# Sharing out the closing work of a mixture-of-experts block: who mixes, who weights, who sums

**Trace summary.** One profiled execution on the slowest core, in us unless ns is written; L12 is line 12 of the kernel. 1 busy time (PEld: TensorE's weight loads), 2 busy tenths in 40 slices (PEclk: granted clock), 3 DMA queues, 4 the chain that ended last, 5 costly groups with the idle time before them and its releaser, 6 DMA issues.

```text
span 181.4 us, 4699 instructions
## 1 busy us (share of the span) xinstructions
PE 166.2 (92%) x1114; PEld 134.2 (74%) x1114; DVE 132.2 (73%) x485; ACT 123.9 (68%) x323; POOL 112.1 (62%) x160
## 2 busy tenths in 40 slices
PE   2999899999979798698998999999999999999992
PEld 1537575776837546477886998999999999998991
DVE  1776645675586757887986887787887878898773
ACT  6147778978337554766776887887888888878520
POOL 7266899996777667347874444455554444998400
PEclk9999999999999999999999999999999999999998
DMA  4996975999111124324313222112111224514353
GB/s 144 230 273 205 263 259 162 360 381 327 59 59 46 59 73 98 84 73 120 91 43 90 62 62 61 59 58 60 43 54 48 58 59 133 158 33 141 90 149 113
DMA packets 31264, 22.40 MB, mean 124 GB/s; under 512 B 3074, under 2 KB 30093, under 8 KB 31238
## 3 DMA queue, kind: packets, MB, share of 16 engines
q1 hardware_dynamic: 28326, 17.57, 33.6%
q0 software_dynamic: 2112, 4.14, 6.8%
q10 hardware_dynamic: 800, 0.39, 0.7%
HBM read 15.78 MB, written 6.53 MB: 123 GB/s over the span
## 4 chain that ended last, share of the span: by engine, by line
PE 76%; DVE 9%; POOL 4%; issue 4%; ACT 4%; DMA 1%; DVEq 0%; SPq 0%; POOLq 0%
PE psum L1539 9%; PE psum L1599 5%; PE psum L1404 5%; PE psum L1589 5%; PE psum L1601 5%; PE psum L1600 5%; PE psum L1299 5%; PE psum L1580 4%; PE psum L1300 4%; PE psum L1301 4%; PE psum L1339 4%; PE psum L1373 3%; PE psum L1310 3%; PE psum L1455 2%; PE psum L1555 2%
## 5 line engine op out<-in xcount | busy, mean ns | idle before, releaser
L604 POOL DMA_INDIRECT y_rows<-y,xg x34 | 38.8, 1142 | 32.7 <-ACT y L795 30.9
L574 POOL DMA_INDIRECT xs_rows<-rows,pos_i x32 | 31.0, 968 | 16.3 <-issue 8.5
L1063 DVE TENSOR_TENSOR ex<-psum,rec 128x512 f32<-128x512 f32 x39 | 27.0, 691 | 12.4 <-PE psum L1301 11.4
L1599 PE MATMUL psum<-rec,zt_hi 128*128 x78 | 25.5, 327 | 0.4 <-issue 0.4
L1539 PE MATMUL psum<-rec,st 128*128 x156 | 23.6, 275 | 0.0
L517 POOL TENSOR_TENSOR rec<-raw,rec 128x256 fp32r<-128x256 f32 x32 | 22.0, 724 | 2.4 <-ACT rec L683 2.4
L1600 PE MATMUL psum<-rec,zt_lo 128*128 x78 | 22.0, 282 | 0.0
L1601 PE MATMUL psum<-rec,zt_hi 128*128 x78 | 22.0, 282 | 0.0
L807 ACT ACTIVATE ht<-psum 128x256 f32<-128x256 f32 x39 | 15.0, 384 | 9.2 <-PE psum L1601 8.6
L1539 PEld LDWEIGHTS psum<-rec,st 128*128 128x128 f32 x156 | 20.6, 191 | 0.0
L1299 PE MATMUL psum<-rec,xt 128*128 x39 | 18.6, 476 | 1.2 <-DVE ex L1063 1.1
(11 more groups left out here) (237 smaller groups left out, 392.7 us busy)
## 6 DMA issues: line engine op xcount, KB each, us to landing
xg<-xs_rows SPq DMA_DIRECT2D x39, 65.0 KB, 1.9
raw<-in_L_ffn_w_dram SPq DMA_DIRECT2D x8, 256.0 KB, 4.7
raw<-in_L_ffn_wg_dram SPq DMA_DIRECT2D x4, 512.0 KB
rec<-in_L_ffn_b_dram SPq DMA_DIRECT2D x2, 1024.0 KB, 7.1
raw<-y_rows SPq DMA_DIRECT2D x3, 512.0 KB, 4.3
x<-in_L_attn_x_dram SPq DMA_DIRECT2D x4, 256.0 KB, 4.6
rec<-in_L_ffn_w_dram SPq DMA_DIRECT2D x2, 512.0 KB, 6.0
rec<-in_L_ffn_bg_dram SPq DMA_DIRECT2D x1, 1024.0 KB, 10.4
```

Of the source, the lines that this page charges most:

```text
L574: nc.gpsimd.indirect_dma_start(xs_rows, bass.IndirectOffsetOnAxis(pos_i[:, n:n + 1].bitcast(U32), axis=0), rows[:, b % 2, j, k], None).the ...
L604: nc.gpsimd.indirect_dma_start(y_rows, bass.IndirectOffsetOnAxis(xg[:, t % XR, AT_TO:AT_TO + 1].bitcast(U32), axis=0), y[:, t % YR], None, ...
L1063: vec.tensor_tensor(x12[:], psum[:, UP], b12, ALU.add).then_inc(m_x12, 1)
L1599: mm(acc, hi, w_hi, start=False, stop=False, skip_group_check=True)
```

**Timings so far.**

- median of three executions: 184.42 us (184.0 to 186.22)
- profiled execution, its own time: 183.09 us
- its span in the trace: 181.4 us
- busy: TensorE matmul, VectorE, ScalarE, GpSimd: 92%, 73%, 68%, 62% of the span
- chain that ended last, by engine: TensorE 76%, VectorE 9%, GpSimd 4%, ScalarE 4%
- granted TensorE clock, mean: 0.996

**Computes.**

```python
topv, topi = jax.lax.top_k(logits, TOPK)
probs = jax.nn.softmax(topv, axis=-1)
out = jnp.zeros_like(x)
for e in range(E):
    we = jnp.sum(probs * (topi == e), axis=-1)
    y = _expert_ffn(x, w1[e], b1[e], w2[e], b2[e], wg[e], bg[e], w3[e], b3[e])
    out = out + we[..., None] * y
...
x = x + gb * out
```

**Modification.** GpSimd mixes the third batch, after its last one-hot matrix. VectorE mixes the last batch's loaded pairs, where it mixed the third batch before, and it weights the rows of the last five tiles, with the probability and `gb` in one instruction, in place of ScalarE. TensorE's products of the loaded pairs are gone, and VectorE's closing work is one addition for each half.

```diff
 # SyncE: the store of the last batch's first half
-            sp.wait_ge(out_ready, B)
+            sp.wait_ge(out_ready, B - 1)
...
 # GpSimd, behind choose_tokens(DIRECT - 1)
+            pool.wait_ge(gb_loaded, 16)
+            pool.wait_ge(y_loaded[B - 2], 16)
+            pair = ysb[:, (B - 2) * J * K2:(B - 1) * J * K2].rearrange("p (j k) d -> p j k d", k=K2)
+            to, mine = mixed[:, B - 2], x[:, B - 2]
+            nc.gpsimd.tensor_tensor(to, pair[:, :, 0], pair[:, :, 1], ALU.add).then_inc(third_step, 1)
+            pool.wait_ge(third_step, 1)
+            nc.gpsimd.tensor_tensor(to, to, gb[:, B - 2].unsqueeze(1).to_broadcast([P, J, P]), ALU.mult) \
+                .then_inc(third_step, 1)
+            pool.wait_ge(third_step, 2)
+            nc.gpsimd.tensor_tensor(mine, to, mine, ALU.add).then_inc(third_mixed, 1)
...
 # ScalarE
             def weight(t):
+                if t >= SENT:
+                    return
...
             bias_g(NT - 1)
-            weight(NT - 4)
             st_take(NT - 2)
-            weight(NT - 3)
             silu(NT - 1)
             st_take(NT - 1)
-            weight(NT - 2)
-            weight(NT - 1)
-
-            act.wait_ge(out_ready, B - 1)
+
+            act.wait_ge(third_mixed, 1)
             nc.scalar.dma_start(out_v[:, B - 2], x[:, B - 2]).then_inc(out_stored, 16)
-            act.wait_ge(out_ready, B + 1)
+            act.wait_ge(out_ready, B)
...
 # VectorE, mix_step
                     dve.wait_ge(y_loaded[b], 16)
+                    if b == B - 1:
+                        dve.wait_ge(y_loaded[B], 16)
...
-                    if last == J:
+                    if last == J and b < B - 1:
                         ins.then_inc(out_ready, 1)
+                    if b == B - 1:
+                        done(ins)
...
 # VectorE, the last bias
-                    if t >= 2:
+                    if 2 <= t < SENT + 2:
                         dve.wait_ge(m_y, t - 1)
+                    if t >= SENT + 2:
+                        dve.wait_ge(direct_ready, t - 1 - SENT)
                     vec.tensor_tensor(y1[:, t % 2], psum[:, y_in(t), 0:P], b3, ALU.add).then_inc(m_y1, 1)
+                    if t >= SENT:
+
+                        dve.wait_ge(scattered[t % YR], 16 * (t // YR))
+                        dve.wait_ge(m_y1, t + 1)
+                        vec.scalar_tensor_tensor(out=y[:, t % YR], in0=y1[:, t % 2],
+                                                 scalar=xg[:, t % XR, AT_P:AT_P + 1], in1=gb[:, B - 1],
+                                                 op0=ALU.mult, op1=ALU.mult).then_inc(direct_ready, 1)
...
                     for n in range(3):
-                        mix_step(2, n, 0, J)
+                        mix_step(B - 1, n, 0, J)
 
             for h in range(2):
                 half = slice(h * HALF, h * HALF + HALF)
-                to, mine = mixed[:, B - 1, half], x[:, B - 1, half]
+                mine = x[:, B - 1, half]
                 dve.wait_ge(sum_ready, h + 1)
-                vec.tensor_tensor(to, psum[:, SUM[h], 0:HALF * P].rearrange("p (j d) -> p j d", j=HALF),
-                                  gb[:, B - 1].unsqueeze(1).to_broadcast([P, HALF, P]), ALU.mult) \
-                    .then_inc(gated_ready, 1)
-                dve.wait_ge(gated_ready, h + 1)
-                vec.tensor_tensor(mine, to, mine, ALU.add).then_inc(out_ready, 1)
+                vec.tensor_tensor(mine, psum[:, SUM[h], 0:HALF * P].rearrange("p (j d) -> p j d", j=HALF),
+                                  mine, ALU.add).then_inc(out_ready, 1)
...
 # TensorE, sum_rows
-                pe.wait_ge(m_y, t + 1)
+                pe.wait_ge(direct_ready, k + 1)
...
                     down(NT - 1)
-                    sum_pairs()
                     sum_rows(SENT + 3)
                     sum_rows(SENT + 4)
```

More of the change, by code:

```diff
@@ L306, in adaln_block @@
         y_loaded = [sem(f"y_loaded{n}") for n in range(B + 1)]
+        third_step = sem("third_step")
+        third_mixed = sem("third_mixed")
+        direct_ready = sem("direct_ready")
         out_ready = sem("out_ready")
@@ L313, in adaln_block @@
         sum_ready = sem("sum_ready")
-        gated_ready = sem("gated_ready")
         rec_all = rec[:, :, :].rearrange("p e n -> p (e n)")
@@ L1558, in sum_rows @@
                         ins.then_inc(sum_ready, 1)
[L1560 to L1567, removed]
             for i in range(NT + 3):
```

**After the run.** Slower: a run takes 2.3% more time than it did.

The changed kernel takes 189.0 us (median of six executions, 188.24 to 190.01) and the kernel before 184.55 us (six executions). The ratio is 1.0234, with a 95% interval from 1.0183 to 1.0284: it is slower, by some 4.4 us; whether by more than 2% the interval leaves open. Its profiled execution took 188.66 us with a span of 186.8 us, against 183.09 and 181.4 us before.

A forecast was written before the change was run, and what follows sets the result against it. TensorE was taken to bound the closing chain; of 2.5 us removed (1.73 us pair products, about 0.8 us VectorE steps), VectorE's queue left about 0.65 us, giving 183.8 us, 8 times in 10 between 182.6 and 185.0 us.

The forecast's parts named there:

- GpSimd's mix of the third batch is free: On GpSimd: starting at 169.9 us, three steps at twice 0.724 us end near 174.3 us, adding nothing to the time.
- The way to the other side: GpSimd and VectorE slow each other while both mix; VectorE's stretch of some 7 us grows by a fifth: 185.2 us.
- VectorE's queue gives back most of what TensorE saves: In the last twelve microseconds: of 2.5 us removed, VectorE's added work ahead of the last y1 leaves about 0.65 us.
- 0.94 us more ahead of the last y1: VectorE's three added weightings, 1.17 us, less 0.23 us of idle time, move the last tile's y1 to near 176.4 us.
- the 0.39 us of the forecast: On VectorE: each added weighting with its wait for y1, 0.29 us as for y1, the rest an estimate.
- What was saved behind the last y1: Last y1 near 176.4 us, last sum ends at 178.0 us, one VectorE step closes at 178.4 instead of 179.08 us.
- a forecast of 0.65 us: On VectorE: the last y1 starts near 176.4 us and its weighting ends near 177.05 us, ahead of the last sum.
- the forecast's 0.9 us: On TensorE: the last sum's part of 1.35 us, after the last weighting, ending at 178.0 us.
- the 0.65 us of gain: At the kernel's end: what is left of 2.5 us removed, closing at 178.4 us instead of 179.08 us.

**Why the prediction was wrong.**

The forecast was a small gain, from 184.4 to 183.8 us, with 182.6 to 185.0 us as its range; the kernel took 189.0 us against 184.55 us.

**The step that failed: that GpSimd's mix of the third batch is free.** It was costed by GpSimd's own time alone: three steps that end near 174.3 us. That time was right: they took 4.31 us for a forecast of 4.34 us, and ended at 174.82 us in the changed kernel, where they also began later (170.51 us for 169.9 us). What was missed is what they do to VectorE, and this is the main cause of the outcome. While GpSimd added and multiplied pairs of tiles from SBUF, VectorE instructions with two SBUF operands stood still: one weighting took 1.82 us in place of 0.35 us, two additions 2.78 us in place of 0.76 us. VectorE's stretch from the y1 (the addition of the last bias) of tile 35 to that of tile 38, the last, was 11.49 us; with GpSimd's mix taken out of the changed kernel it was 7.99 us, and the kernel took 184.85 us, 1.0058 times the 183.71 us of the kernel before in the same session. Put alone into the kernel before, the same three instructions took that stretch from 6.49 to 10.26 us and the kernel to 189.05 us, 1.0299 times before. So the mix costs 3.5 us of VectorE's stretch in the changed kernel, and 3.8 us in the kernel before.

The Trainium skill, "SBUF — State Buffer", section "Who interferes with whom", states that a VectorE instruction with two SBUF inputs contends with a GpSimd instruction that reads SBUF, not with one that only writes it, and that their shared port pair is an exclusive lock. The traces agree for the mix and for writing: with iotas, which read no tile, in place of the mix, 4.36 us of GpSimd work, the same two additions took 0.76 us. They differ on a reading instruction with one tile as its input: without the mix a weighting took 0.35 us (at 170.22 us) under GpSimd's comparison for the last one-hot matrix (169.15 to 170.74 us).

**The way to the other side was named, and mis-sized.** The prediction had "GpSimd and VectorE slow each other" as its strongest counter-case, but as a fifth of some 7 us, 1.4 us, and a time of 185.2 us. It is no slowing by a share. VectorE stands still through nearly all of GpSimd's time: of the 4.3 us of mixing (170.51 to 174.82 us) it lost 3.5 us, and the one product that it ran in between took its full speed, 0.41 us.

**That VectorE's queue gives back most of what TensorE saves: right in kind, too small in size.** The forecast was 0.94 us more ahead of the last y1. Without the mix it was 1.50 us (7.99 for 6.49). From a tile's y1 to the next instruction it took 0.20 us before (172.06 to 172.26 us) and 0.67 us with a weighting between them (173.75 to 174.42 us), 0.47 us for the 0.39 us of the forecast, three times. A wait that the change adds behind the mix's third step makes 0.22 us more: from that step's start to the y1 it is 0.83 us (176.99 to 177.82 us) for 0.61 us (174.83 to 175.44 us). These make 0.46 of the 0.56 us; the rest is not assigned. With ScalarE weighting again and the mix kept, the kernel still took 187.82 us, so this is the smaller part.

**What was saved behind the last y1: too large.** From that y1 to the end the forecast was 2.0 us, down from 3.64 us. Without the mix it took 2.42 us. From the y1 to the last sum's start it is 0.80 us (177.82 to 178.62 us) for a forecast of 0.65 us. That sum starts on a TensorE that waited 2.55 us, and it is 0.75 us until VectorE adds its first half (179.37 us), where half of the forecast's 0.9 us is 0.45 us. So without the mix it is 10.41 us from tile 35's y1 to VectorE's last step, no shorter than the 10.13 us before: the 0.65 us of gain were never there.

**The clock was not in the sum.** In the changed kernel TensorE waited 2.07, 0.54 and 2.91 us ahead of its last sums, the granted clock fell to 0.50, 1.2 GHz, and the last sum took 2.08 us. From the last y1 to the end it took 3.34 us, and 2.42 us without the mix, where the clock was still at 1.00 through that sum. So of the 4.70 us in the closing stretch, 3.50 are VectorE standing still, 0.92 go with the lower clock behind it, and 0.28 are the rest of the change. That the 0.92 us are due to the mix is not shown: with the iotas in its place the clock fell to 0.50 too, after a wait of 2.51 us, and the sum took 2.08 us; without the mix it fell at 180.9 us, 1.1 us behind the last sum, and five of the ten executions there had as low a mean clock (0.974 to 0.979) as the changed kernel (0.966 to 0.978). With the mix added to the kernel before, whose pair products on TensorE stand ahead of its last sums, the clock stayed at 1.00 and the last sum took 1.16 us.

**What stays open.** Some 0.8 us between the two profiled spans lie ahead of all changed instructions. Between 69 and 81 us the granted clock dips to 0.50 in the kept traces of the changed kernel and of all four kernels made from the two, and not in that of the kernel before. Executions of the kernel before with a mean clock of 0.98 to 0.99 have no kept trace, so whether the dip is commoner in the others was not tested.

**What to carry to other kernels.**

Before work is moved to GpSimd, look at what VectorE does in that stretch: if it reads two SBUF tiles for each instruction and is itself near the path, the move can cost most of the time for which GpSimd adds or multiplies tiles: here 3.5 of 4.3 us. In a trace, compare one line's durations on one shape: an instruction that takes 1.82 us in one place and 0.35 us in others is held, and counts as busy. And when an engine's work is shortened at the end of a chain, follow the next queue first: here VectorE's order of work, with a whole-batch mix ahead of the last y1, would have eaten the gain without any blocking.

**What the runs showed of the hardware that was not expected.**

- Operands in PSUM matter. From 21 to 40 us of the changed kernel GpSimd ran subtractions on SBUF tiles nearly without a pause, and VectorE's instructions with PSUM among their inputs were not held: the 128x512 one below took 0.75 us under them and 0.75 us later (at 58.9 us), with no GpSimd subtraction near it. No VectorE instruction with two wide SBUF inputs ran under the subtractions, so the contrast is with the mix. The trace of before shows the same 0.75 us. Timeline of the changed kernel:

```profile
21.38 15.12 POOL L519 TENSOR_TENSOR rec<-raw,rec 128x256 fp32r<-128x256 f32 x22
24.53 0.75 DVE L1159 SCALAR_TENSOR_TENSOR x<-psum,rinv,x 128x512 f32<-128x512 f32 x1 [2.25 <-PE psum L1425]
```

- GpSimd's one-input comparison against a column of scalars held VectorE less. Under it the product of two SBUF tiles took 0.77 us once in the changed kernel, for a median of 0.425 us over its 39 tiles, but other two-input instructions passed under it at full speed (a 128x256 addition of 0.42 us at 165.51 us, the comparison being at 164.66 to 166.44 us). The trace of before has one such case too, of 0.79 us, at 161.18 us.
- The recorded starts don't tell who holds whom. The held weighting is recorded as starting at 170.13 us, 0.38 us ahead of the GpSimd instruction that held it, and would have been done at 170.48 us. With the mix added to the kernel before, the held product starts 0.67 us ahead (170.79 for 171.46 us).
